# LayerNorm's application on VectorE instead of GpSimd, and one pair of score products in the other order

## The edit

The two loops that apply LayerNorm move from GpSimd's program into VectorE's; GpSimd keeps the two small instructions that make the reciprocal standard deviation. In VectorE's round the first LayerNorm stands after the second group's maxima, the second one at the end of the round. In the fourth group TensorE does the high scores ahead of the low ones, and VectorE takes their maxima in the same order.

```diff
-            def normalize_x(n):
+            def invert_x(n):
                 pool.wait_ge(mv_done, T * (n + 1))
...
-                pool.wait_ge(rstd_done, n + 1)
-                need(pool, xt_done, n)
-                for t in range(T):
-                    pool.tensor_scalar(xn[:, t, :], h_ring[:, n % H_RING, t, :], mv[:, t, 0:1], rstd[:, t:t + 1],
-                                       ALU.subtract, ALU.mult).then_inc(xn_done, 1)
...
@@ block.vector
+            def normalize_x(n):
+                dve.wait_ge(rstd_done, n + 1)
+                need(dve, xt_done, n)
+                for t in range(T):
+                    nc.vector.tensor_scalar(xn[:, t, :], h_ring[:, n % H_RING, t, :], mv[:, t, 0:1],
+                                            rstd[:, t:t + 1], ALU.subtract, ALU.mult).then_inc(xn_done, 1)
+
+            def normalize_y(n):
+                dve.wait_ge(rstd2_done, n + 1)
+                need(dve, yt_done, n)
+                for t in range(T):
+                    nc.vector.tensor_scalar(yn[:, t, :], y[:, n % 2, t, :], mv2[:, t, 0:1],
+                                            rstd2[:, t:t + 1], ALU.subtract, ALU.mult).then_inc(yn_done, 1)
...
                     max_hi(i, 1)
+                if live(i + 2):
+                    normalize_x(i + 2)
                 if live(i - 1):
                     turn_values(i - 1, 0)
...
                     add_y(i - 2)
                 if live(i):
+                    max_hi(i, 3)
                     max_lo(i, 3)
-                    max_hi(i, 3)
                 if live(i - 1):
                     turn_values(i - 1, 2)
                     turn_attn(i - 1, 0)
+                if live(i - 2):
+                    normalize_y(i - 2)
...
@@ block.tensor
                 if live(i):
+                    hi_scores(i, 3)
                     lo_scores(i, 3)
-                    hi_scores(i, 3)
```

More of the change, by code:

```diff
@@ L418, in normalize_x, with invert_y @@
                 pool.tensor_tensor(rstd[:, :], var[:, :], power[:, :], ALU.pow).then_inc(rstd_done, 1)
-                pool.wait_ge(rstd_done, n + 1)
-                need(pool, xt_done, n)
-                for t in range(T):
-                    pool.tensor_scalar(xn[:, t, :], h_ring[:, n % H_RING, t, :], mv[:, t, 0:1], rstd[:, t:t + 1],
-                                       ALU.subtract, ALU.mult).then_inc(xn_done, 1)
-            def normalize_y(n):
+            def invert_y(n):
                 pool.wait_ge(mv2_done, T * (n + 1))
@@ L430, in normalize_y @@
                 pool.tensor_tensor(rstd2[:, :], var2[:, :], power[:, :], ALU.pow).then_inc(rstd2_done, 1)
[L431 to L435, removed]
             def second_part(n):
@@ L500, in _ @@
                 if live(i + 2):
-                    normalize_x(i + 2)
+                    invert_x(i + 2)
                 if live(i - 2):
@@ L510, in _ @@
                 if live(i - 2):
-                    normalize_y(i - 2)
+                    invert_y(i - 2)
         @block.scalar
```

## The computation

```python
gray = einsum('bchw,c->bhw', x, w)
edges = conv(gray, scharr)                  # two 3x3 filters
h = abs(edges).sum(axis=1) / 2
n = layernorm(h)                            # (h - mean) / sqrt(var + 1e-5)
Q, K, V = n @ W_dq @ W_uq, n @ W_dkv @ W_uk, n @ W_dkv @ W_uv
scores = where(causal, Q @ K.T / 4, -inf)   # 16 heads
h = h + (softmax(scores) @ V) @ W_o
h = h + layernorm(h) @ sign(weight).T
```

## Baseline

| | |
|---|---|
| time, median of 3 runs | 447.95 us (447.52 to 449.37) |
| time of the profiled execution | 445.27 us |
| its span | 443.5 us |
| PE, PEld busy | 363.3 us, 251.8 us |
| DVE, ACT, POOL busy | 260.8 us, 246.9 us, 248.2 us |
| POOL L422 (xn), L434 (yn) | 39.4 us, 38.9 us in 32 instructions each |
| mean granted clock of TensorE | 0.949 |

### Its profile

One profiled execution on the slowest core, in us unless ns is written; L12 is line 12 of the kernel. 1 busy time (PEld: TensorE's weight loads), 2 busy tenths in 40 slices (PEclk: granted clock), 3 DMA queues, 4 the chain that ended last, 5 costly groups with the idle time before them and its releaser, 6 DMA issues.

```text
span 443.5 us, 9693 instructions
## 1 busy us (share of the span) xinstructions
PE 363.3 (82%) x3526; PEld 251.8 (57%) x3526; DVE 260.8 (59%) x491; ACT 246.9 (56%) x433; POOL 248.2 (56%) x361
## 2 busy tenths in 40 slices
PE   0037476878899999999999999999999998998764
PEld 0014244555667676767676767575757575765542
DVE  1521355555858585858585858585857576775420
ACT  1012142756676766666666666666666667667400
POOL 8441553726675757575757575757574746324402
PEclk9999586889999999999999999999999999999966
DMA  3995486959596959595959696957665253420000
GB/s 120 240 226 146 125 217 186 250 165 248 161 247 167 245 163 240 163 246 164 243 171 235 169 236 175 219 165 188 180 157 161 75 167 110 154 77 4 24 25 24
DMA packets 72184, 74.04 MB, mean 167 GB/s; under 512 B 6378, under 2 KB 65994, under 8 KB 72138
## 3 DMA queue, kind: packets, MB, share of 16 engines
q1 hardware_dynamic: 72138, 73.42, 63.1%
HBM read 51.97 MB, written 21.04 MB: 165 GB/s over the span
## 4 chain that ended last, share of the span: by engine, by line
PE 63%; ACT 8%; DMA 7%; DVE 7%; POOL 6%; issue 6%; SPq 3%; POOLq 0%; ACTq 0%; DVEq 0%
PE bank L805 15%; PE bank L927 8%; PE bank L816 7%; PE bank L863 4%; DVE rest L692 4%; PE bank L831 4%; PE bank L841 4%; PE bank L895 3%; PE bank L850 3%; PE bank L930 3%; PE bank L878 3%; PE bank L798 2%; PE bank L865 2%; ACT parts L542 2%; SPq L304 2%
## 5 line engine op out<-in xcount | busy, mean ns | idle before, releaser
L697 DVE TENSOR_REDUCE top<-bank 128x4 f32<-128x1024 f32 x64 | 78.1, 1220 | 2.2 <-PE bank L865 2.0
L561 ACT ACTIVATE probs<-bank 128x1024 f32<-128x1024 f32 x64 | 65.5, 1024 | 9.9 <-PE bank L897 8.2
L704 DVE TENSOR_REDUCE top<-bank 128x4 f32<-128x512 f32 x64 | 44.0, 687 | 42.5 <-PE bank L878 42.5
L692 DVE TENSOR_TENSOR rest<-bank,parts 128x512 f32<-128x512 f32 x32 | 20.6, 686 | 66.7 <-ACT parts L542 66.7
L816 PE MATMUL bank<-rows,band 102*32 102x256 f32 x512 | 35.2, 421 | 22.7 <-DMA rows<-gray_padded 14.3
L468 POOL TENSOR_TENSOR attn<-u,recip 128x256 f32<-128x256 f32 x32 | 19.8, 618 | 57.8 <-DVE recip L715 57.8
L895 PE MATMUL bank<-q_st,k_st 99*128 99x256 bf16 x256 | 45.9, 272 | 3.2 <-ACT top_rows L555 2.2
L863 PE MATMUL bank<-k_st,q_st 96*128 96x256 bf16 x256 | 47.8, 281 | 0.0
L555 ACT COPY top_rows<-bank 24x256 bf16<-24x256 bf16 x32 | 11.6, 361 | 65.1 <-PE bank L944 65.1
L927 PE MATMUL bank<-probs,v_ring 128*32 128x256 f32 x512 | 41.8, 398 | 5.1 <-DVE rest L692 4.5
L410 POOL TENSOR_TENSOR h_ring<-edge 128x512 f32<-128x512 f32 x16 | 20.2, 1265 | 37.6 <-ACT edge L526 37.6
(11 more groups left out here) (87 smaller groups left out, 736.8 us busy)
## 6 DMA issues: line engine op xcount, KB each, us to landing
x_sb<-in_x SPq DMA_DIRECT2D x16, 768.0 KB, 7.3
rows<-gray_padded SPq DMA_DIRECT2D x48, 256.0 KB
qk_parts<-parts SPq DMA_DIRECT2D x16, 768.0 KB, 4.8
q_st<-qk_parts SPq DMA_DIRECT2D x96, 128.0 KB, 2.9
k_st<-qk_parts SPq DMA_DIRECT2D x96, 128.0 KB, 3.0
gray_padded<-gray SPq DMA_DIRECT2D x16, 258.0 KB, 3.5
out_dram<-z SPq DMA_DIRECT2D x16, 256.0 KB, 2.7
rows<-gray_padded SPq DMA_DIRECT2D x32, 24.0 KB
```

Of the source, the lines that this page charges most:

```text
L561: nc.scalar.activation(probs[:, g, :, 0:S], ps_k0, ACT.Exp, scale=SCALE).then_inc(exp0_done, 1)
L692: nc.vector.tensor_tensor(rest[:, i, :, :], ps_qk[i], parts[:, n % 2, 4 * i, :, :], ALU.subtract).then_inc(rest_done, 1)
L697: nc.vector.tensor_reduce(top[:, 1, g // 2, :, g % 2], ps_hi, AX.X, ALU.max, negate=True).then_inc(max_hi_done, 1)
L704: nc.vector.tensor_reduce(top[:, 0, g // 2, :, g % 2], ps_lo, AX.X, ALU.max, negate=True).then_inc(max_lo_done, 1)
```

## Forecast, written ahead of the run

TensorE's in-order queue was taken to bound the middle (22.4 us an image), a chain of waits through the engines both ends. 447.95 - 7.5 (LayerNorm) - 3.2 (score order), rounded to 437.5 us; 8 in 10 between 432.5 and 443.5.

## Measured

Run time went down by 1.2%.

The kernel with the change took 443.12 us (median of 4 runs, 441.98 to 444.40), against 448.51 us before (median of 4 runs, 447.52 to 449.37). The ratio is 0.9881, with a 95% interval of 0.9843 to 0.9920: 5.4 us less, about half of what was forecast.

What follows compares the result with a forecast made beforehand.

Steps and rivals of the forecast that it cites:

- The front, 3.5 us forecast: Before the pipeline fills: two whole LayerNorm pairs (and part of a third) on the chain get shorter, giving 3.5 us.
- The middle, 3.2 us forecast: Fourth group: high scores first let maximum and edge filters end 0.25 us earlier in 13 images, 3.2 us.
- The way to a slower kernel that the prediction named: Later low maximum delays ScalarE beyond its slack, 0.6 us in 13 images; 452 us; slower by over 0.5%: 0.05.
- The drain, 4 us forecast: While the pipeline drains: three LayerNorm pairs on the chain, the second counted at 0.5 us, give 4 us.
- LayerNorm's term: Chain at both ends: GpSimd's 2.45 us per pair becomes 0.6 to 0.8 on VectorE, about 1.7 us each, 7.5 together.

## Looking back

### Why only half of the predicted gain came

The main cause of the measured 5.4 us is LayerNorm's move, and it pays in the drain. The kernel with that move alone took 439.87 us, ratio 0.9857 (0.9784 to 0.9931), and its drain, from the last edge filters to the end, 91.91 us instead of 98.37. The new score order alone took 448.28 us, ratio 1.0010 (0.9977 to 1.0043): it gains in the middle and gives it back in the drain.

*The front, 3.5 us forecast: the step that failed.* The prediction took two LayerNorms off the chain at 1.7 us each and carried the sum to the end. The shortening itself was there. In the profiled pair the second image's projection started 3.73 us earlier (49.36 against 53.09 us). From there it melted: its operand parts (the bf16 parts of Q and K, which go through DRAM) were stored 2.79 us earlier (61.71 against 64.50), since the filters and projections behind it took 4.94 us instead of 4.01, at a lower granted clock (0.50 and 0.80 where it had been 0.64 and 1.00); they had landed 1.60 us earlier (70.58 against 72.18), since the store took 8.9 us instead of 7.7; the next maximum rows (the maxima that the score products need, also moved by DMA) were issued 1.26 us earlier and landed 0.35 us later; image 4's filters started 0.92 us later. In five profiles of kernels with full loads these filters started at 99.66 and 103.77 us with LayerNorm on GpSimd, and at 100.58, 99.72 and 102.60 us with it on VectorE: a scatter of 4 us in which no gain can be seen.

The same five profiles show where it goes. One round earlier the gain still stands: image 3's filters started at 76.49 and 76.50 us with LayerNorm on GpSimd, and at 71.88, 72.94 and 73.92 us with it on VectorE. But the store of the parts took 7.7 and 7.5 us where it began at 64.5 and 64.7 us, and 8.9, 9.7 and 9.5 us where it began at 61.7, 60.9 and 62.1 us; and the score products behind the maximum rows started at 90.51 and 91.96 us against 90.87, 89.79 and 91.18. So with full loads most of what was left of the lead goes in the two transfers and the loads issued between them. The stretch from those products to image 4's filters then took 9.2 to 11.8 us, longest (11.8 and 11.4 us) where the granted clock between 90 and 100 us was lowest (0.59 and 0.51), with LayerNorm on either engine; that is a good part of the scatter.

With two thirds of x's traffic taken out of the front in both kernels, the changed one started those products 3.3 us ahead of the other, and the clock took that lead: its filters came 0.55 us later, after TensorE had stood 1.58 and 2.12 us and then run at a granted clock of 0.50 (1.2 GHz). With 16 throw-away matmuls in that idle time the clock stayed at 1.00 (2.4 GHz), and the stretch from the products to the filters fell from 11.8 to 7.7 us; the time went from 437.23 to 434.13 us, with overlapping intervals. The Trainium skill ("TensorE: Matmul & The Clock Gate", Part 1) says that the throttled state is the default and activity releases it; these rows agree. The kernel with full loads was not run with such filling, and why an earlier store takes longer to land is not shown.

*The middle, 3.2 us forecast: right in mechanism and nearly in size.* The prediction let the high scores of the fourth group go first, so that the edge filters behind their maximum start 0.25 us earlier in each of 13 images. An undisturbed round went from 22.39 to 22.17 us, 0.22 instead of 0.25, and the order alone gives the same 22.17, LayerNorm alone the old 22.39. Over the 11 rounds of the stretch that is 2.4 us; of the 13 rounds that the prediction counted, two lie in the front. In the profiled pair only 1.1 us of it is seen: the first round was 0.42 us longer than before, and one other took 22.85 us, with a transfer of the maximum rows (6.18 us) on the chain. The way to a slower kernel that the prediction named, a later low maximum that delays ScalarE beyond its slack, did not open in the middle: ScalarE had its edges done 0.45 us before the projections that it reads next.

*The drain, 4 us forecast: LayerNorm's term right in sum, a cost left out.* LayerNorm's move takes 0.50 us from the stretch between the last filters and VectorE's sum that opens image 14's second LayerNorm, and 3.15 us from the second LayerNorms of images 14 and 15 behind it (the same with either score order, once two products that ran at differing clocks are set aside): 3.65 us. That the sum fits is in part luck: 1.7, 0.5 and 1.7 us had been counted for the last three LayerNorms, and they gave about 0.5, 1.3 and 1.8. The cost left out is that of the score order. In the rounds without filters the high scores gain nothing by being first, while the low maximum, now behind the 1.23 us of the high one, holds ScalarE's refill of the bank, the next refill behind it, and the next round's products. That costs 2.27 us in the kernel with the order alone, and 2.76 us when LayerNorm is on VectorE (72.20 us from the last filters to image 14's sum, against 69.44). With the old order put back in just those rounds the stretch took 69.44 us again. The prediction had counted the order only in the 13 rounds that have filters.

So, in the profiled pair, the drain's 2.6 us are: 3.15 us from LayerNorm, 2.90 us from two f32 products (feed-forward of image 14, projection of image 15), which ran at the higher clock this time (3.97 us together instead of 6.87), less 2.26 us in the stretch up to image 14's sum, where the order's 2.76 us outweigh LayerNorm's 0.50, and 1.2 us for a last product and store that took longer. The prediction had no term for the clock. In all three profiles with LayerNorm on GpSimd (one of them with thinned loads) those two products took 1.4 to 2.9 us more than 3.97 us; in the five with it on VectorE one took 1.7 us more and the others nothing. TensorE's wait ahead of them was shorter on VectorE (0.96 us instead of 2.29); whether that keeps the clock up was not tested, and the one exception had waited no longer (0.97 us).

Together: the profiled pair differs by 2.8 us, 1.1 in the middle and 2.6 in the drain less 0.9 in the front. With an undisturbed middle (2.4 us) and nothing for the front it would be 5.0 of the 5.4 us between the medians, but the front's scatter is as large as what is missing, and the drain's 2.6 us hold 2.90 us of clock, so this agreement is not to be pressed.

### What to carry to other kernels

Work taken off the chain is worth its length only up to the next thing that the chain waits for: while a pipeline fills, look at what the transfers and TensorE's clock will do with an early arrival before the saving is carried to the end. An order within a round that serves one consumer should be costed in the rounds in which that consumer is absent, too: here it paid 0.22 us a round while the filters ran and cost over 2 us in the three rounds behind them.

### What the runs showed of the hardware that was not expected

- The same LayerNorm instruction on 128x256 f32 values took 1,240 ns on GpSimd and 406 ns on VectorE, three to one. The Trainium skill ("GPSIMD Engine Reference", section 4.1) puts GpSimd at about half VectorE's speed for elementwise work with two inputs and roughly at line rate with one; this instruction has one tensor and two per-partition operands, and the measurement decides.
- Extra matmuls shortened a stretch of useful work: with 16 of them in the idle time ahead of it, it took 7.7 us instead of 11.8, at a granted clock of 1.00 where it had been at 0.50 for most of it.
- A transfer of 12 KB (the maximum rows) took 6.7 us from issue to landing in the front of the changed kernel, with a DMA share of 1.09 from 84 to 88 us and 0.80 from 88 to 92 us. The store of image 1's operand parts took longer the earlier it began: 7.5 and 7.7 us from 64.7 and 64.5 us, 8.9 to 9.7 us from 60.9 to 62.1 us, in five kernels with full loads.
